# Joined gate/up tails, two gate/up steps inside the mix stage, and a reordered projection

**Profiler page.** One profiled execution on the slowest core, in us unless ns is written; L12 is line 12 of the kernel. 1 busy time (PEld: TensorE's weight loads), 2 busy tenths in 40 slices (PEclk: granted clock), 3 DMA queues, 4 the chain that ended last, 5 costly groups with the idle time before them and its releaser, 6 DMA issues.

```text
span 1435.1 us, 32809 instructions
## 1 busy us (share of the span) xinstructions
PE 1381.9 (96%) x13432; PEld 684.7 (48%) x13433; DVE 860.5 (60%) x993; ACT 651.2 (45%) x1291; POOL 212.4 (15%) x381
## 2 busy tenths in 40 slices
PE   8898999999999999999999978999999999999998
PEld 4444344444444444444434234444446878778433
DVE  3377788888888888888888153765531111111243
ACT  2224778778778777777777721201011011010000
POOL 1101410000000000000003305000002333333100
PEclk9999999999999999999999998999999999999999
DMA  5426111111011111011113254401007999998511
GB/s 180 132 85 210 42 38 45 43 39 43 12 44 45 37 45 41 13 44 45 42 50 105 67 161 157 167 0 34 27 0 241 324 330 324 333 321 269 151 53 51
DMA packets 88873, 157.59 MB, mean 110 GB/s; under 512 B 10400, under 2 KB 32032, under 8 KB 88752
## 3 DMA queue, kind: packets, MB, share of 16 engines
q1 hardware_dynamic: 76528, 130.45, 28.9%
q0 software_dynamic: 5696, 12.78, 3.9%
q10 hardware_dynamic: 6528, 12.58, 2.3%
HBM read 119.80 MB, written 35.59 MB: 108 GB/s over the span
## 4 chain that ended last, share of the span: by engine, by line
PE 87%; issue 6%; ACT 3%; DVE 2%; DMA 1%; POOL 1%; SPq 0%; POOLq 0%; DVEq 0%
PE pair L754 15%; PE pair L707 14%; PE pair L771 13%; PE pair L1207 12%; PE pair L1437 11%; PE pair L1529 6%; PE pair L1447 6%; PE pair L451 4%; PE pair L933 2%; ACT probs L853 1%; DVE rowmax L829 1%; PE pair L432 1%; ACT o_sb L843 1%; PE pair L1426 1%; POOL num L916 1%
## 5 line engine op out<-in xcount | busy, mean ns | idle before, releaser
L829 DVE TENSOR_REDUCE rowmax<-pair 128x1 f32<-128x1024 f32 x512 | 603.3, 1218 | 80.8 <-PE pair L707 65.5
L853 ACT ACTIVATE probs<-pair 128x512 f32<-128x512 f32 x1024 | 535.8, 603 | 161.4 <-PE pair L771 160.1
L771 PE MATMUL pair<-Qa,Ka 99*32 99x512 bf16 x4096 | 407.1, 381 | 3.4 <-DMA Qa<-max_split 2.2
L707 PE MATMUL pair<-Ka,Qa 96*32 96x512 bf16 x3904 | 392.5, 382 | 0.0
L754 PE MATMUL pair<-probs,V_unit 128*32 128x512 f32 x2048 | 267.2, 595 | 5.8 <-ACT probs L853 3.7
L707 PEld LDWEIGHTS pair<-Ka,Qa 96*32 96x32 bf16 x3904 | 110.8, 96 | 177.0 <-DVE rowmax L829 81.8
L771 PEld LDWEIGHTS pair<-Qa,Ka 99*32 99x32 bf16 x4096 | 116.3, 97 | 162.5 <-ACT probs L853 77.1
L1207 PE MATMUL pair<-x1T,wsgu 128*128 128x512 f32 (+1 forms) x384 | 172.3, 604 | 0.2 <-DVEq L1619 0.2
L1437 PEld LDWEIGHTS pair<-xgT,wgu 128*128 128x128 f32 (+1 forms) x1536 | 162.7, 183 | 16.8 <-issue 15.3
L1437 PE MATMUL pair<-xgT,wgu 128*128 128x96 f32 (+1 forms) x1536 | 162.4, 266 | 1.2 <-ACT xgT L1471 1.2
L1207 PEld LDWEIGHTS pair<-x1T,wsgu 128*128 128x128 f32 (+1 forms) x384 | 69.1, 184 | 91.6 <-issue 91.2
(11 more groups left out here) (148 smaller groups left out, 840.8 us busy)
## 6 DMA issues: line engine op xcount, KB each, us to landing
wgu<-in_L_ffn_w_gate_up SPq DMA_DIRECT2D x32, 1408.0 KB, 9.3
wd<-in_L_ffn_w_down SPq DMA_DIRECT2D x32, 512.0 KB, 4.9
o_raw<-o_sb SPq DMA_DIRECT2D x32, 256.0 KB, 2.2
q_parts<-qk_split SPq DMA_DIRECT2D x48, 128.0 KB
Qa<-q_parts SPq DMA_DIRECT2D x32, 192.0 KB
wd<-in_L_ffn_w_down SPq DMA_DIRECT2D x32, 192.0 KB, 5.9
x_in<-in_L_attn_hidden_state SPq DMA_DIRECT2D x4, 1024.0 KB, 6.8
Qa<-q_parts SPq DMA_DIRECT2D x32, 128.0 KB
```

What stands on the lines that cost most here:

```text
L707: mm = nc.tensor.matmul(pair[n % 2][c:c + 32, half * 512:(half + 1) * 512], Qa[buf][0:KR, qb, h, qt * P + c:qt * P + c + 32], Ka[buf][0:KR ...
L771: mm = nc.tensor.matmul(bank(4 + (buf + n) % 3)[c:c + 32, :], Ka[buf][0:KM, kt * P + c:kt * P + c + 32], Qa[buf][0:KM, qb, h, :], start=Tr ...
L829: nc.vector.tensor_reduce(rowmax[qb][:, n:n + 1], tile[:], AX.X, ALU.max).then_inc(s_reduced, 1)
L853: nc.scalar.activation(probs[s % 2][:, h, :], bank(4 + (buf + n) % 3), ACT.Exp).then_inc(exp_done, 1)
```

**Old kernel.**

| | us |
|---|---|
| median of 3 runs | 1434.95 (1434.07 to 1435.74) |
| profiled execution | 1436.86, span 1435.1, granted clock 0.989 |
| busy, TensorE / its weight loads | 1381.9 (96%) / 684.7 |
| busy, VectorE / ScalarE / GpSimd | 860.5 / 651.2 / 212.4 |
| first attention matmul | 126.35 |
| first gate/up step of the shared expert | 909.99 |
| first expert matmul | 1089.04 |
| first down product of the shared expert | 1341.13 |

**Reference program.**

```python
q, k, v = x @ Wq + bq, x @ Wk + bk, x @ Wv + bv          # x (2, 1024, 512)
a = softmax(q @ k.T / sqrt(16)) @ v                      # 4 query heads per key/value head
x1 = layernorm(x + a @ Wo + bo)
logits = x1 @ gate_w.T                                   # 32 experts: 3 of 8 groups kept, 6 chosen
y = sum over chosen e: w_e * (silu(g_e) * u_e) @ w_down[e]      # g_e, u_e = x1 @ w_gate_up[e], width 352
gs, us = split(x1 @ ws_gate_up)                          # shared expert, 704 each
out = layernorm(x1 + y + (silu(gs) * us) @ ws_down)
```

**Change tried.** Projection: the first x block comes in four pieces, each transposed as it lands; the jobs run K first; the split buffers are four instead of two; unit 0 is loaded within block 1; the 24 score tiles start at block 2 and none is left in block 3's V stage; the gate-weight transposes and the split of the first row maxima move into block 3. Mix: two gate/up steps of block 0 run between batch 0 and batch 1, and batch 1's first two projections follow them. Shared expert: the tails of gate and up form one 128-column product, with rows 0 to 63 gate and 64 to 127 up; the tail's hidden values are kept in the lower half for even and the upper half for odd token tiles, and its down products of two token tiles use the two halves of the array's rows. The one-hot tables start at step 6 instead of 4.

```diff
-FIRST_TABLE_STEP = 4
+FIRST_TABLE_STEP = 6
+AHEAD = 2
+QB = 4
 def early_tile(blk, j, a):
-    i = (blk - EARLY) * (2 * JOBS + BT) + 2 * j + a - SKIPPED
-    return i if i >= 0 else None
+    if blk < EARLY or j == JOBS and blk > EARLY:
+        return None
+    return (blk - EARLY) * (2 * JOBS + BT) + 2 * j + a
 # project_sync
-    sp.dma_start(x_in[0][:], xf[0:BLK, :].rearrange("(t p) h -> p t h", p=P)).then_inc(x_loaded[0], 16)
+    for t in range(BT):
+        sp.dma_start(x_in[0][:, t, :], xf[t * P:(t + 1) * P, :]).then_inc(x_first[t], 16)
+    sp.dma_start(Wk_sb[:], ...).then_inc(wk_loaded, 16)
     sp.dma_start(Wq_sb[:], ...).then_inc(wq_loaded, 16)
...
-    if blk == EARLY:
-        for k in range(2):
-            sp.wait_ge(parts_stored[k], 3 * 16 * (JOBS + 1))
-        load_unit(sp, 0, 0)
     for j in range(JOBS):
...
+        if blk == EARLY - 1 and j == 1:
+            for k in range(QB):
+                sp.wait_ge(parts_stored[k], 3 * 16 * ((m + QB - k) // QB + 1))
+            load_unit(sp, 0, 0)
+        if m == NBLK * JOBS - 2:
+            max_to_rows(sp, 0, 0, 0)
 # project_tensor
+    def turn_first(t):
+        pe.wait_ge(x_first[t], 16)
+        for c in range(HC):
+            last = nc.tensor.transpose(bank(t)[:, c * P:(c + 1) * P], x_in[0][:, t, c * P:(c + 1) * P], ident[:])
+        last.then_inc(x_turned, 1)
-    w = Wq_sb[:, :, j * P:(j + 1) * P] if j < HC else Wk_sb[:]
+    w = Wk_sb[:] if j == 0 else Wq_sb[:, :, (j - 1) * P:j * P]
 # attend_sync
-    sp.dma_start(wsgu[:], ws_gate_up.rearrange("(c p) n -> p c n", p=P)).then_inc(w2_loaded, 16)
+    for col, off, n in ((0, 0, full * P), (full * P, SI, full * P), (2 * full * P, full * P, TAIL),
+                        (2 * full * P + TAIL, SI + full * P, TAIL)):
+        sp.dma_start(wsgu[:, :, col:col + n], ws_gate_up[:, off:off + n]...).then_inc(w2_loaded, 16)
 # mix_tensor
     project_next(b, t + 2) if t + 2 < 2 * BT
-    elif b + 1 < NB:
-        project_next(b + 1, t + 2 - 2 * BT)
...
     turn_logits(b, 1)
+    if b == 0:
+        for f in range(AHEAD):
+            gate_up(pe, 0, f)
+        for t in range(2):
+            project_next(1, t)
+def gate_up(pe, blk, f):
+    f0, step = f * P, NSF * blk + f
+    pe.wait_ge(s_hidden, step + 1)
+    if f == NSF - 1:
+        for c in range(HC):
+            last = nc.tensor.matmul(gate_bank(blk, f), wsgu[:, c, 2 * f0:2 * f0 + P], x1T[blk][:, c, :], ...)
+        last.then_inc(s_gate, 1)
+    else:
...
+        for dst, off, done in ((gate_bank(blk, f), 0, s_gate), (up_bank(blk, f), (NSF - 1) * P, s_up)):
...
 # shared_tensor, route
-    if step == 1:
+    if step == AHEAD + 1:
         route_tensor(pe)
 # shared_hidden, the tail
+    dve.wait_ge(s_tails, 2 * blk + 2)
+    nc.vector.tensor_tensor(odd_even(hid(blk, f)[0:TAIL, :])[0], odd_even(s_sig[f % 2][0:TAIL, :])[0],
+                            odd_even(gate_bank(blk, f)[TAIL:P, :])[0], ALU.mult).then_inc(s_evens, 1)
+    nc.vector.tensor_tensor(odd_even(hid(blk, f)[TAIL:P, :])[1], odd_even(s_sig[f % 2][TAIL:P, :])[1],
+                            odd_even(gate_bank(blk, f)[TAIL:P, :])[1], ALU.mult).then_inc(s_hidden, 1)
 # shared_vector
-    if step == TABLES_MADE + 2:
+    if step == TABLES_MADE + 1:
         slot_rows(dve)
 # finish_tensor
+    for t0 in range(0, TT, 2):
+        for t in (t0, t0 + 1):
...
+            for f in range(NSF - 1):
+                nc.tensor.matmul(bank(DOWN_BANKS[t % 8]), hid(blk, f)[:, tok], wsd[:, f, :], ...)
+        for t in (t0, t0 + 1):
+            blk, tok, row = t // BT, slice(t % BT * P, t % BT * P + P), t % 2 * TAIL
+            nc.tensor.matmul(bank(DOWN_BANKS[t % 8]), hid(blk, NSF - 1)[row:row + TAIL, tok],
+                             wsd[row:row + TAIL, NSF - 1, :], start=False, stop=True,
+                             tile_position=(row, 0)).then_inc(s_down, 1)
```

More of the change, by code:

```diff
@@ L145, in build @@
         qk_rest = [sb(f"qk_rest{k}", [P, BLK], F32, st1) for k in range(2)]
-        qk_split = [sb(f"qk_split{k}", [P, 3, BLK], BF16, st1) for k in range(2)]
+        qk_split = [sb(f"qk_split{k}", [P, 3, BLK], BF16, st1) for k in range(QB)]
         st1.close()
@@ L181, in build @@
         x_res = [sb(f"x_res{k}", [P, BT, H], F32, st3) for k in range(2)]
+        hid_first = sb("hid_first", [P, AHEAD, BLK], F32, st3)
+        s_sig = [sb(f"s_sig{k}", [P, BLK], F32, st3) for k in range(2)]
         st3.close()
@@ L191, in build @@
         sb("x1T_rest", [P, 25 * P], F32, st4)
-        s_hid = [sb(f"s_hid{blk}", [P, NSF, BLK], F32, st4) for blk in range(NBLK)]
-        s_sig = [sb(f"s_sig{k}", [P, BLK], F32, st4) for k in range(2)]
+        s_hid = [sb(f"s_hid{blk}", [P, NSF if blk > 0 else NSF - AHEAD, BLK], F32, st4) for blk in range(NBLK)]
         st4.close()
@@ L215, in build @@
         st5.close()
+        wk_loaded = sem("wk_loaded")
+        bias_loaded = sem("bias_loaded")
         wq_loaded = sem("wq_loaded")
-        w_loaded = sem("w_loaded")
+        wv_loaded = sem("wv_loaded")
         w2_loaded = sem("w2_loaded")
@@ L224, in build @@
         bias_ready = sem("bias_ready")
+        x_first = [sem(f"x_first{t}") for t in range(BT)]
         x_loaded = [sem(f"x_loaded{k}") for k in range(2)]
@@ L237, in build @@
         part3 = sem("part3")
-        parts_stored = [sem(f"parts_stored{k}") for k in range(2)]
+        parts_stored = [sem(f"parts_stored{k}") for k in range(QB)]
         gw_loaded = sem("gw_loaded")
@@ L299, in build @@
         s_silu = sem("s_silu")
+        s_tails = sem("s_tails")
+        s_evens = sem("s_evens")
         s_hidden = sem("s_hidden")
@@ L326, in build, with hid, gate_bank, up_bank @@
         f_stored = [sem(f"f_stored{k}") for k in range(FR)]
+        def hid(blk, f):
+            if blk > 0:
+                return s_hid[blk][:, f, :]
+            return hid_first[:, f, :] if f < AHEAD else s_hid[0][:, f - AHEAD, :]
+        def gate_bank(blk, f):
+            return bank(6) if blk == 0 and f < AHEAD else bank(f % 2)
+        def up_bank(blk, f):
+            return bank(7) if blk == 0 and f < AHEAD else bank(2 + f % 2)
         waited = {e.engine: sem(f"waited_{n}") for n, e in (("pool", nc.gpsimd), ("dve", nc.vector), ("sp", nc.sync))}
@@ L338, in build, with max_to_rows @@
         EARLY_TILES = S_PER_STEP * LEAD
-        SKIPPED = (NBLK - EARLY) * (2 * JOBS + BT) - EARLY_TILES
         def early_tile(blk, j, a):
-            i = (blk - EARLY) * (2 * JOBS + BT) + 2 * j + a - SKIPPED
-            return i if i >= 0 else None
+            if blk < EARLY or j == JOBS and blk > EARLY:
+                return None
+            return (blk - EARLY) * (2 * JOBS + BT) + 2 * j + a
         def job_bank(blk, j):
             return bank(2 + j) if blk < EARLY else bank(4 + (JOBS * (blk - EARLY) + j) % 3)
+        def max_to_rows(sp, u, qb, buf):
+            sp.wait_ge(max_ready, 2 * u + qb + 3)
+            for s in range(3):
+                sp.dma_start(Qa[buf][KR + s:KR + s + 1, qb, :, :].rearrange("a h n -> a (h n)"),
+                             max_split[qb][:, s, :]).then_inc(max_rows[qb], 16)
@@ L379, in project_sync, with split_max @@
                     for s in range(3):
-                        dst = q_parts[j * P // HD:(j + 1) * P // HD, s, :, tok] if j < HC else k_parts[s, :, tok]
-                        sp.dma_start(dst, qk_split[m % 2][:, s, :]).then_inc(parts_stored[m % 2], 16)
+                        dst = k_parts[s, :, tok] if j == 0 else q_parts[(j - 1) * P // HD:j * P // HD, s, :, tok]
+                        sp.dma_start(dst, qk_split[m % QB][:, s, :]).then_inc(parts_stored[m % QB], 16)
+                    if blk == EARLY - 1 and j == 1:
[4 more added lines that the diff above has]
+                        max_to_rows(sp, 0, 0, 0)
                 if blk == EARLY:
                     load_unit(sp, 1, 1)
+        def split_max(pool, u, qb):
+            pool.wait_ge(max_kept, 2 * u + qb + 1)
+            pool.wait_ge(max_rows[qb], 48 * u + 48)
+            settle(pool)
+            step = 3 * (2 * u + qb)
+            nc.gpsimd.tensor_copy(max_split[qb][:, 0, :], max_full[qb][:]).then_inc(max_step, 1)
+            pool.wait_ge(max_step, step + 1)
+            settle(pool)
+            nc.gpsimd.tensor_tensor(max_rest[:], max_full[qb][:], max_split[qb][:, 0, :], ALU.subtract).then_inc(max_step, 1)
+            pool.wait_ge(max_step, step + 2)
+            settle(pool)
+            nc.gpsimd.tensor_copy(max_split[qb][:, 1, :], max_rest[:]).then_inc(max_step, 1)
+            pool.wait_ge(max_step, step + 3)
+            settle(pool)
+            nc.gpsimd.tensor_tensor(max_split[qb][:, 2, :], max_rest[:], max_split[qb][:, 1, :],
+                                    ALU.subtract).then_inc(max_ready, 1)
         def project_pool(pool):
@@ L397, in project_pool @@
                 pool.wait_ge(consts_made, 3 + k)
[L398 to L403, removed]
-        def project_tensor(pe):
-            pe.wait_ge(consts_made, 5)
```

(134 more changed lines are left out.)

79 lines of the change are left out of this document (30 added, 49 removed).

**Outcome.** New time over old: 0.9871, so faster.

The kernel after takes 1415.73 us (median of 4, 1414.46 to 1417.60) against 1434.51 us: ratio 0.9871, 95% interval 0.9858 to 0.9883. That is 18.8 us faster, 15 us less than forecast and 1.7 us above the range. The profiled execution took 1417.6 us, its span is 1415.9 us.

A forecast was written before the change was run, and what follows sets the result against it. TensorE, busy 96% of the span, was taken as the bound, so shortening its queue or closing holes counts. Projection -7, mix -12, tails -11 and down -4 sum to -34 us: 1401 us, range 1387 to 1414.

The forecast's parts named there:

- Tails: Shared expert's gate/up: four steps lose half of 7.06 us (-14), first gather exposed about 2, one-hot work perhaps 1: -11 us.
- VectorE's work between the steps: Gate/up steps: one-hot work may cost 1 us; in the case for slower it eats the gain of the halved steps.
- Projection: Start of the kernel: earlier loads, score tiles from block 2 and K first start attention 10 to 11 us sooner; net -7.
- the term for the row maxima: Unit 0: the 2.18 us wait for the row maxima may grow by 3 to 4, as later weights load under a shorter stretch.
- Mix: Border of the two batches: two gate/up steps fill the 9.16 us hole, second half some 7 us shorter, ends near 914: -12.
- Down products: Shared expert's down stage: eight pairs side by side save 7 us, VectorE handling the last two tiles in turn adds 3: -4.

**Why the prediction was wrong.**

The direction was right, the size was not: 34 us were forecast, 18.8 came. The main cause is that two waits of TensorE for small transfers grew far more than forecast and took back most of what two of the four terms had saved: 12.02 us for row maxima whose transfers stood behind weight loads (2.18 before), and 7.13 us for the first expert's gathered rows (0.84 before). With both removed, by issuing the loads later and starting the routing's tables one step earlier, the kernel took 1403.9 us (ratio to before 0.9780 against 0.9871): some 13 of the missing 15 us.

- Tails (gate and up of the last 64 columns joined in one product), forecast -11 us: this is the step that failed most. The four joined tails do halve their steps (3.68 us against 7.06), and gate/up as a whole got 9.0 us shorter. But the forecast exposed the gather of the first expert's rows by "about 2 us"; it was 7.13 us. The last table product now ends at 1062.74, with one short step of TensorE behind it; VectorE and GpSimd take until 1066.67 to issue the gather, 0.36 us behind SyncE's first load of further expert weights, and it lands in 6.6 us. In the kernel before it was issued 9.8 us ahead of these loads and landed in 3.2. So the forecast missed the length of the chain and the loads beside it; the share of the loads, some 3.4 us, is read from traces and was not tried alone. TensorE's clock fell as well (granted 0.50 behind that wait), and the first expert's product took 8.41 instead of 5.17 us. From the end of the mix to the second expert the net is +0.9 us instead of -11. With the tables started one step earlier alone the kernel took 1409.5 us (ratio to before 0.9826 against 0.9871), the gather wait gone.
- VectorE's work between the steps, put at 1 us within that term (one-hot tables): of the 14 us that four halved steps are worth, 5 were lost within gate/up. Most of it is VectorE's routing: from the end of the mix to the step behind the first tail the kernel takes 29.3 us, of which VectorE is busy for 27.8, while TensorE's own products there are 25 us at full clock. The low clock in this stretch (granted 0.72 from 914 to 921 us) costs nothing: with the tables one step earlier it was 1.00 throughout, and the stretch took 29.25 us.
- Projection, forecast -7 us: the attention started 10.4 us sooner, as forecast (10 to 11), but the term for the row maxima, "may grow by 3 to 4", was mis-sized: the wait for unit 0's second row maxima grew by 9.84 us, and only 1.8 us were left. The weights for later stages stand ahead of these small transfers: the split was ready at 131.6 us, SyncE issued it at 138.6, and it landed at 148.8. These loads began 5.1 us sooner than before and not 10.4, so they moved from 2.0 us ahead of the attention's start to 3.3 us behind it. With those loads issued at the end of unit 0 instead, the wait fell to nothing and the kernel took 1409.7 us (ratio 0.9827), in spite of a new wait of 3.86 us in the next unit. With one whole load of the gate/up weights instead of four pieces (columns mixed up, the same amount of work) the wait was still 9.45 us. The Trainium skill, DMA: Bandwidth & Descriptors, section Queues, rings and completion order, says that each DMA engine consumes a queue's descriptors in ring order; the trace agrees, with 8.93 us from last issue to landing behind the loads and 1.7 us without them.
- The two together: with both edits the kernel came within 3 us of the forecast. So these two terms hold the miss, but that it came so near is in part luck: the down products gave 3 us more than forecast, a wait of 4.10 us stayed in the next unit, and the first expert's product still took 8.34 us.
- Mix (two gate/up steps between the two batches), forecast -12 us: -11.3 us at the end of the stage, but only in part for the stated reason. With the two steps put back alone, 4.5 us of it remained, and the kernel was only some 3 us slower (1420.0 us, ratio 0.9891, interval overlapping): in these single traces the move gains 6.9 us at the end of the two steps and returns 3.6 in the steps behind, where VectorE's routing now falls on a short tail step.
- Down products (two tail products side by side), forecast -4 us: the mechanism held, the size was low. All products took 78.7 instead of 88.6 us, the end behind the last product grew from 5.5 to 8.3 us, net -7.1. With the tail products one after another the kernel took 1423.1 us (ratio 0.9916). The Trainium skill, TensorEngine Tiling (Array Packing), section Key Properties, says that tiles work independently of each other; the trace agrees, as two tail products of 64 rows took 1.13 us together and one alone 1.12.

**What to carry to other kernels.**

When a stage gets shorter, list what was hidden under it and is not shortened with it, each with the time from its trigger to its landing: here the weight loads in SyncE's order, and the chain from the last table through VectorE and GpSimd to the gather, 10.7 us (1062.7 to 1073.4) for what looked like a spare step. Put bulk loads behind the small transfers that something waits for soon, whichever engine issues them: the row maxima behind the weights and the gather beside the expert weights were the same loss twice. An exposed wait of TensorE can also cost by the slower products after it, but the wait alone does not tell how much: behind 7.0 to 7.2 us the same product took 7.04 to 8.46 us, behind 1.78 us 6.79 in one run and 8.34 in another, and behind 0.84 us 5.17.

**What the runs showed of the hardware.**

Issuing a load is not a fixed cost: in the kernel after, SyncE took 0.41 us for Wo and 2.93 us for two pieces of 128 KB issued while the earlier loads were under way. A gather issued by GpSimd is slowed by loads that SyncE issues: 3.2 us to landing ahead of the expert weight loads, 6.5 to 6.6 us when issued some 0.36 us behind the first of them. A tail product of 64 rows alone costs 1.12 us where five full ones beside it take 4.56 us, so pairing saved more than a full product's time: two token tiles take 9.84 us (start to start) against 11.08 one after another.
